# A transformer layer on one core: the causal mask moved from TensorE to VectorE's maximum pass, and a rearranged last unit

**Profile.** How to read it: one execution, slowest core, us unless ns; L and a number is a source line. 1 busy time by engine, 2 the same in 40 slices (tenths; PEclk the granted TensorE clock), 3 DMA queues, 4 the chain that set the end, 5 groups by cost and what they waited for, 6 DMA issues and landing times.

```text
span 1087.8 us, 19027 instructions
## 1 busy us (share of the span) xinstructions
PE 1046.8 (96%) x6738; PEld 917.8 (84%) x6738; DVE 719.7 (66%) x1489; ACT 658.6 (61%) x1448; POOL 749.5 (69%) x654
## 2 busy tenths in 40 slices
PE   3999999999999999999999999999999999999996
PEld 3888888888878888888988888898888889888885
DVE  5867778778778766656665565666566556656575
ACT  3577656666665656656665566666556666656552
POOL 3826776767766575768678687867867877685751
PEclk9999999999999999999999999999999999999999
DMA  6221416212121211223332232332223232222112
GB/s 231 59 64 39 117 40 116 60 28 48 43 58 35 54 41 39 59 69 73 87 93 48 67 80 69 96 81 70 64 65 98 61 84 55 72 64 48 41 59 97
DMA packets 51629, 75.43 MB, mean 69 GB/s; under 512 B 12240, under 2 KB 29008, under 8 KB 51408
## 3 DMA queue, kind: packets, MB, share of 16 engines
q1 hardware_dynamic: 46144, 67.66, 23.7%
q0 software_dynamic: 5392, 6.56, 4.1%
HBM read 33.94 MB, written 10.90 MB: 41 GB/s over the span
## 4 chain that ended last, share of the span: by engine, by line
PE 79%; POOL 8%; DVE 4%; DMA 3%; ACT 3%; issue 2%; SPq 0%; DVEq 0%; POOLq 0%; ACTq 0%
PE ps L285 22%; PE ps L287 21%; PE ps L286 21%; PE ps L409 10%; PE ps L470 2%; DMA qs<-qb 2%; POOL qs L1526 2%; POOL qb L1529 2%; POOL qb L1525 2%; PE ps L399 1%; PE ps L482 1%; DMA fin_y<-token_sum 1%; DVE acc L1421 1%; POOL q_l L1073 1%; DVE nmax L1388 1%
## 5 line engine op out<-in xcount | busy, mean ns | idle before, releaser
L1525 POOL TENSOR_TENSOR qb<-qb,k_sb 128x512 f32<-128x512 f32 x128 | 170.9, 1336 | 236.3 <-DMA qs<-qb 235.9
L1388 DVE TENSOR_REDUCE nmax<-ps 128x1 f32<-128x128 f32 (+7 forms) x256 | 191.0, 752 | 63.9 <-PE ps L399 63.6
L959 ACT ACTIVATE prob<-ps,nmax 128x128 f32<-128x128 f32 (+7 forms) x256 | 190.3, 743 | 61.9 <-DVE nmax L1388 61.1
L970 ACT ACTIVATE ptd_h<-ps 128x128 fp32r<-128x128 f32 (+3 forms) x256 | 108.7, 436 | 191.1 <-PE ps L409 190.6
L1397 DVE TENSOR_TENSOR ptd_l<-ps,ptd_h 128x128 fp32r<-128x128 f32 (+3 forms) x256 | 124.6, 487 | 84.3 <-ACT ptd_h L970 81.4
L1529 POOL TENSOR_TENSOR qb<-qb,qs 128x512 f32<-128x512 f32 x128 | 165.8, 1295 | 19.0 <-POOL qs L1526 1.0
L409 PE MATMUL ps<-k_sb,prob 128*128 128x128 f32 x1152 | 172.7, 274 | 6.2 <-DVE ptr_l L1397 3.9
L1526 POOL TENSOR_TENSOR qs<-qs,k_sb 128x512 f32<-128x512 f32 x128 | 172.9, 1351 | 0.0
L409 PEld LDWEIGHTS ps<-k_sb,prob 128*128 128x128 f32 x1152 | 132.8, 141 | 18.5 <-issue 7.3
L285 PE MATMUL ps<-k_h,q_h 128*128 128x512 f32 (+3 forms) x384 | 140.9, 367 | 4.1 <-ACT prob L959 3.6
L1421 DVE SCALAR_TENSOR_TENSOR acc<-ps,rinv,acc 128x256 f32<-128x256 f32 x256 | 111.1, 476 | 33.9 <-PE ps L287 33.9
(11 more groups left out here) (175 smaller groups left out, 2668.5 us busy)
## 6 DMA issues: line engine op xcount, KB each, us to landing
qs<-qb SPq DMA_DIRECT2D x256, 128.0 KB
ew<-epack SPq DMA_DIRECT2D x16, 768.0 KB, 4.3
rqk<-wqk SPq DMA_DIRECT2D x16, 256.0 KB, 3.0
xt<-x SPq DMA_DIRECT2D x4, 512.0 KB, 5.0
rv<-wvp SPq DMA_DIRECT2D x8, 256.0 KB, 3.3
ro<-wop SPq DMA_DIRECT2D x16, 128.0 KB, 2.3
token_table<-xn SPq DMA_DIRECT2D x4, 512.0 KB, 4.7
token_sum<-token_table SPq DMA_DIRECT2D x1, 2048.0 KB, 9.1
```

The source lines that it names most:

```text
L959: act.activation(prob[:, t % 2, 0:w], score[t % 2][:, 0:w], ACT.Exp, bias=nmax[:, t:t + 1], accum_out=rsum[:, t:t + 1]).then_inc(exp_done, 1)
L970: act.activation(turned(0, t, j0, w), src, ACT.Copy).then_inc(pth_done, 1)
L1388: dve.tensor_reduce(nmax[:, t:t + 1], score[t % 2][:, 0:(t + 1) * P], AX.X, ALU.max, negate=True).then_inc(max_done, 1)
L1525: pool.tensor_tensor(qb[:, i, :], qb[:, i, :], cos_sb[:, c], ALU.mult).then_inc(rope_a, 1)
```

**Starting point.**

| what | before |
|---|---|
| time, median of 3 runs | 1086.73 us (1086.23 to 1088.49) |
| the profiled execution's own time | 1089.67 us |
| its span | 1087.8 us |
| TensorE busy | 1046.8 us (96%), 6738 matmuls |
| VectorE busy | 719.7 us (66%) |
| ScalarE busy | 658.6 us (61%) |
| GpSimd busy | 749.5 us (69%) |
| maximum pass (VectorE), all 256 | 191.0 us, mean 752 ns; 683 ns for 512 columns |
| reciprocal of 128x4 (VectorE) | 171 ns |

**Computes.**

```python
q, k = rope(x @ wq.T + bq), rope(x @ wk.T + bk)
attn = einsum('bihd,bjhd->bhij', q, k) / sqrt(128)
attn = where(triu(ones(s, s), k=1), -inf, attn)      # causal mask
o = einsum('bhij,bjhd->bihd', softmax(attn), v)
out = x + o @ wo.T + bo + residual + experts(xn) + shared(xn)
```

**Change tried.** The mask matmul is left out. A tile `maskr` of 1024 columns holds zeros, and the mask in its last 128 columns. VectorE's reduction is replaced by one instruction that adds `maskr` to the scores, negates them, writes them back to PSUM, and gives the minimum; the exponential then reads them with scale -1. In the last unit the second weighted sum is made in two column halves with copies, subtractions and output projections of their own, and the token sums have four buffers, all loaded at once when the experts are done; their additions have other places in VectorE's order.

```diff
             def scores(n, t):
-                    three(pe, dst[:, j], (q_h[s][:, i], q_l[s][:, i]), (k_h[s][:, j], k_l[s][:, j]), True, c < t // 4)
-                pe.matmul(dst[:, t * P:(t + 1) * P], maskb[:, 0:P], maskb[:, P:2 * P], start=False,
-                          stop=True).then_inc(s_done, 1)
+                    ins = three(pe, dst[:, j], (q_h[s][:, i], q_l[s][:, i]), (k_h[s][:, j], k_l[s][:, j]), True, True)
+                ins.then_inc(s_done, 1)
...
             def maxes(n, t):
-                dve.tensor_reduce(nmax[:, t:t + 1], score[t % 2][:, 0:(t + 1) * P], AX.X, ALU.max,
-                                  negate=True).then_inc(max_done, 1)
+                w = (t + 1) * P
+                dve.tensor_tensor_reduce(out=score[t % 2][:, 0:w], in0=score[t % 2][:, 0:w], in1=maskr[:, SEQ - w:SEQ],
+                                         scale=-1.0, scalar=3e38, op0=ALU.add, op1=ALU.min,
+                                         accum_out=nmax[:, t:t + 1]).then_inc(max_done, 1)
...
             def exps(n, t):
-                act.activation(prob[:, t % 2, 0:w], score[t % 2][:, 0:w], ACT.Exp, bias=nmax[:, t:t + 1],
+                act.activation(prob[:, t % 2, 0:w], score[t % 2][:, 0:w], ACT.Exp, bias=nmax[:, t:t + 1], scale=-1.0,
...
+            def weighted_part(u, h):
+                if h:
+                    pe.wait_ge(ptl_done, NTG * u + NTG)
+                else:
+                    pe.wait_ge(ptl_done, NTG * u + 8)
+                    pe.wait_ge(vl_done, 4 * (u // 2) + 4)
+                bank = take("PW" if h else "PV", u, 1)
+                d = slice(u % 2 * DK, (u % 2 + 1) * DK)
+                last = 5 + 2 * h
+                for j in range(last + 1):
+                    o = slice((2 * h + (j == last)) * P, (2 * h + 2) * P)
...
+                    ins = three(pe, bank[:, o], (v_h[:, j, d], v_l[:, j, d]), pt, j == 0, j == last)
+                ins.then_inc(pv_done, 1)
...
-            for g in range(8, NTG):
-                turn(UNITS - 1, g)
-            outproj(UNITS - 1, 0, 0)
-            outproj(UNITS - 1, 0, 1)
-            weighted(UNITS - 1, 1, range(8))
-            outproj(UNITS - 1, 1, 0)
-            outproj(UNITS - 1, 1, 1)
+            u = UNITS - 1
+            turn(u, 8)
+            turn(u, 9)
+            outproj(u, 0, 0)
+            outproj(u, 0, 1)
+            weighted_part(u, 0)
+            turn(u, 10)
+            turn(u, 11)
+            outproj(u, 1, 0)
+            weighted_part(u, 1)
+            outproj(u, 1, 1)
...
                 if n == UNITS - 2:
                     sp.wait_ge(scattered, 16 * EXPERTS)
-                    sp.dma_start(fin_y[:, :, :], y_t[0]).then_inc(yin, 16)
+                    for q in range(NG):
+                        sp.dma_start(fin_y[q][:, :, :], y_t[q]).then_inc(yin[q], 16)
...
             for n in range(UNITS):
...
-                add_rest(n, 0)
                 maxes(n, 3)
...
-                add_rest(n, 1)
+                add_rest(n, 0)
                 maxes(n, 5)
...
-                add_rest(n, 2)
                 maxes(n, 7)
                 turned_lo(n, 6)
                 turned_lo(n, 7)
+                add_rest(n, 1)
                 out_lo(n, 0)
...
             u = UNITS - 1
+            add_rest(u, 2)
+            dve.wait_ge(yadd_done, 3)
+            add_out(u, 0, 0)
+            add_out(u, 0, 1)
+            out_lo_part(u, 0)
             turned_lo(u, 10)
             turned_lo(u, 11)
             add_rest(u, 3)
             recips(u, 1)
-            add_out(u, 0, 0)
-            add_out(u, 0, 1)
-            out_lo(u, 1)
+            dve.wait_ge(yadd_done, 4)
             add_out(u, 1, 0)
+            out_lo_part(u, 1)
             add_out(u, 1, 1)
```

More of the change, by code:

```diff
@@ L104, in layer @@
         ident, cos_sb, sin_sb = k_sb[:, C_ID:C_ID + P], k_sb[:, C_COS:C_COS + SEQ], k_sb[:, C_SIN:C_SIN + SEQ]
-        maskb = sb("maskb", [P, 2 * P], BF16)
+        maskb = sb("maskb", [P, P], BF16)
+        maskr = sb("maskr", [P, SEQ], BF16)
         cols_sb = sb("cols_sb", [P, 2 * KC])
@@ L160, in layer @@
             eth, eh = sb("eth", [P, P], where=ex), sb("eh", [P, P], where=ex)
+        with ExitStack() as fn:
+            fin_y = [sb(f"fin_y{q}", [P, GT, DM], where=fn) for q in range(NG - 1)]
         sb("router_end", [P, 3328])
@@ L185, in layer @@
         ptr = [sb(f"ptr_{s}", [P, GT, CH], F32R) for s in "hl"]
-        fin_y = sb("fin_y", [P, GT, DM])
+        fin_y.append(sb(f"fin_y{NG - 1}", [P, GT, DM]))
         cbc, ones = sb("cbc", [P, DM]), sb("ones", [P, P])
@@ L196, in layer @@
         wts_out, trash_out = sem("wts_out"), sem("trash_out")
-        cnt_out, cnt_in, yin, stored = sem("cnt_out"), sem("cnt_in"), sem("yin"), sem("stored")
+        cnt_out, cnt_in, stored = sem("cnt_out"), sem("cnt_in"), sem("stored")
+        yin = [sem(f"yin{q}") for q in range(NG)]
         vec_step = sem("vec_step")
@@ L205, in layer @@
         swh_ready, swl_ready, maskb_ready, bqs_ready = sem("swh_ready"), sem("swl_ready"), sem("maskb_ready"), sem("bqs_ready")
+        zeros_ready, maskr_ready = sem("zeros_ready"), sem("maskr_ready")
         tanh_ready, shh_ready, shl_ready = sem("tanh_ready"), sem("shh_ready"), sem("shl_ready")
@@ L264, in emptied @@
                 return ol_done, 2 * n + i + 1
+            if k == "PW":
+                return ol_done, 2 * n + 3
             if k == "OP":
@@ L434, in weighted @@
                     ins.then_inc(pv_done, 1)
+            def weighted_part(u, h):
[9 more added lines that the diff above has]
+                    o = slice((2 * h + (j == last)) * P, (2 * h + 2) * P)
+                    if j < 4:
+                        pt = [ptr[i][:, j, o] for i in range(2)]
+                    else:
+                        pt = [ptd[i][:, j - 4, P + o.start:P + o.stop] for i in range(2)]
+                    ins = three(pe, bank[:, o], (v_h[:, j, d], v_l[:, j, d]), pt, j == 0, j == last)
+                ins.then_inc(pv_done, 1)
             def outproj(u, c, i2):
@@ L438, in outproj @@
                     return
+                if u == UNITS - 1 and c == 1:
+                    pe.wait_ge(ol_done, 2 * u + 2 + i2)
+                elif i2 == 0:
+                    pe.wait_ge(ol_done, 2 * u + c + 1)
                 if i2 == 0:
-                    pe.wait_ge(ol_done, 2 * u + c + 1)
                     pe.wait_ge(wol_done, head_of(u) + 1)
@@ L736, in _ @@
                     sp.wait_ge(scattered, 16 * EXPERTS)
-                    sp.dma_start(fin_y[:, :, :], y_t[0]).then_inc(yin, 16)
-            for q in range(NG):
+                    for q in range(NG):
+                        sp.dma_start(fin_y[q][:, :, :], y_t[q]).then_inc(yin[q], 16)
+            for q in range(2):
                 sp.wait_ge(yadd_done, q + 1)
[L740 to L743, removed]
+                sp.dma_start(out_t[q], acc[:, GT * q:GT * (q + 1), :]).then_inc(stored, 16)
+            sp.wait_ge(yadd_done, NG)
             sp.wait_ge(add_done, 4 * (UNITS - 1) + 2)
@@ L809, in mask_hi @@
                 act.wait_ge(id_in, 16)
-                act.activation(maskb[:, :], k_sb[:, C_ID:C_MASK + P], ACT.Copy).then_inc(maskb_ready, 1)
+                act.activation(maskb[:, :], k_sb[:, C_ID:C_ID + P], ACT.Copy).then_inc(maskb_ready, 1)
+                act.wait_ge(zeros_ready, 1)
+                act.activation(maskr[:, SEQ - P:SEQ], k_sb[:, C_MASK:C_MASK + P], ACT.Copy).then_inc(maskr_ready, 1)
             def shared_w(i):
@@ L976, in out_hi, with out_hi_part @@
                 act.activation(oh[c][:, :], rbank("PV", u, c), ACT.Copy).then_inc(oh_done, 1)
+            def out_hi_part(u, h):
+                act.wait_ge(pv_done, 2 * u + 2 + h)
+                o = slice(2 * h * P, (2 * h + 2) * P)
+                act.activation(oh[1][:, o], rbank("PW" if h else "PV", u, 1)[:, o], ACT.Copy).then_inc(oh_done, 1)
             def expert_tanh(n):
@@ L1061, in _ @@
                     v_hi(act, n, 3)
+                if n == UNITS - 1:
+                    out_hi_part(n, 0)
                 turned_hi(n, 10)
             turned_hi(UNITS - 1, 11)
-            out_hi(UNITS - 1, 1)
+            out_hi_part(UNITS - 1, 1)
         def rope_lo(eng, m, i):
@@ L1171, in _ @@
             dve.memset(zcol[:, :], 0.0).then_inc(zero_ready, 1)
+            dve.memset(maskr[:, :], 0.0).then_inc(zeros_ready, 1)
             stats(0, 0)
@@ L1387, in maxes @@
                 dve.wait_ge(s_done, TILES * n + t + 1)
-                dve.tensor_reduce(nmax[:, t:t + 1], score[t % 2][:, 0:(t + 1) * P], AX.X, ALU.max,
-                                  negate=True).then_inc(max_done, 1)
+                if n == 0 and t == 0:
+                    dve.wait_ge(maskr_ready, 1)
+                w = (t + 1) * P
+                dve.tensor_tensor_reduce(out=score[t % 2][:, 0:w], in0=score[t % 2][:, 0:w], in1=maskr[:, SEQ - w:SEQ],
+                                         scale=-1.0, scalar=3e38, op0=ALU.add, op1=ALU.min,
```

(12 more changed lines are left out.)

**Effect.** The kernel now needs 2.4% less time.

The changed kernel takes 1061.64 us (median of 4 runs, 1060.11 to 1063.4) against 1087.61 us of the kernel before in the same comparison: a ratio of 0.976, with a 95% interval of 0.9745 to 0.9775, so 26.0 us less (24.5 to 27.7). The profiled execution took 1061.38 us.

A forecast was written before the change was run, and what follows sets the result against it. The prediction took TensorE alone to set the pace in the middle of the kernel. From 1086.7 us it took 28 for the masks and 4 for the end, near 1055, and put 1056 us, range 1048 to 1073.

The forecast's parts named there:

- TensorE sets the pace, so its work becomes time: Mid-kernel TensorE is busy 299.60 of 300 us, VectorE 178.94; work leaving TensorE shortens the run unless VectorE becomes the wait.
- A mask costs 0.13 us, 33 us for 256, 28 counted: On TensorE, each of 256 removed mask matmuls is worth about 0.13 us, 33 us together, of which 28 were counted.
- The 5 us taken off for new waits on exponentials: Estimated cut from 33 to 28 us: with about 1 us less matmul time per unit, TensorE sometimes waits for exponentials.
- VectorE's pass costs the same plus a short read-out: On VectorE, 684 ns against 683 for 512 columns, plus a 0.1 to 0.2 us read-out: 25 to 50 us in all.
- The case of a pass of twice the time: New pass needs twice the reduction's time: VectorE gains some 190 us, TensorE stalls, end near 1100 us; slower given 0.07.
- The end gives 4 us: At the kernel's end, four buffers remove VectorE's 3.28 us wait for GpSimd's token sum; with the half-width sum, 4 us.
- The half-width weighted sum: In the last unit, it shortens the last copy and subtraction by some tenths of a us, within the 4 us.
- the rounding up to 1056: The terms summed to near 1055 us; the forecast was put at 1056.

**Why the prediction was right in direction and size, with the mask sized too high.**

The main cause is the mask matmuls that left TensorE. With the mask alone moved to VectorE the kernel took 1065.03 us instead of 1087.28: 22.3 us (19.6 to 24.5), of 26.0 for the whole change. In the middle TensorE is busy 299.60 of 300 us before and 299.68 after, and a unit shrinks from 32.01 and 32.07 us to 31.23 and 31.21.

- **TensorE sets the pace, so its work becomes time: right.** What each removed mask took from TensorE's timeline appears in the unit period.
- **A mask costs 0.13 us, 33 us for 256, 28 counted: the step that missed; 22.3 measured.** The 0.13 was read at one place, where a product of three matmuls follows the mask, and multiplied by all 256. Four or five of the eight masks of a unit cost that much. Two or three stand ahead of transposes, and there a mask costs 0.05 to 0.07 us: the late start behind the transposes is paid with and without it. One stands ahead of a projection and costs 0.09. With mask matmuls put back ahead of transposes only, two in a unit, the unit grew by 0.14 us, 0.07 for each. In all a unit gains about 0.82 us, which would be 26 us in 32 units. Part of the rest was lost where TensorE stands waiting. At the third unit's last maximum the traces are only 0.41 us apart (162.63 and 162.22 us) where 2.5 would be due, and in the two units up to there TensorE's waits came to 1.4 us before and 2.2 after. The unit with the routing on VectorE took 35.24 us before and 35.17 after: in the changed kernel two of its VectorE instructions were held up beside GpSimd, by 1.1 us each, in the kernel before only one of them, and TensorE stood up to 1.92 us for VectorE there, against 1.08 before. How the remainder divides is not shown, as the traces are single executions.
- **The 5 us taken off for new waits on exponentials: the wrong reason.** In sum TensorE's waits for exponentials did not grow: for the scores and the transposes they were 3.6 and 0.9 us before, 2.4 and 1.0 after. One of the two longer units in the middle of the changed kernel does show such a wait, of 0.21 us, but the kernel before has longer units of this kind too. That the discount led towards the measured size was luck.
- **VectorE's pass costs the same plus a short read-out: right in the durations.** 691 ns for 512 columns against 683, and 142 ns for the read-out, 36.3 us in all (25 to 50 were forecast). As time of VectorE it is less: in the timeline the next instruction often starts together with the read-out (both at 1042.04 us in the last unit), and VectorE's busy time over the whole span rises only from 719.7 to 726.5 us. The case of a pass of twice the time, with an end near 1100 us, did not occur.
- **The end gives 4 us: right.** With the last unit alone rearranged and the masks left on TensorE the kernel gained 3.8 us (1083.47 against 1087.28), and on top of the moved mask 3.4 (1065.03 to 1061.64). In the kernel before, TensorE stood 3.87 us behind VectorE, which stood 3.28 us behind GpSimd's sum of tokens, which had stood 6.37 us for the load into the one buffer. With four buffers and the new places VectorE's four additions wait for nothing; the two were not tried apart. The half-width weighted sum was counted for some tenths; what it gives is open: with the sum joined again the kernel took 1062.09 us in the median, 0.45 more, but its traced execution had a longer end. The waits of GpSimd and TensorE in the kernel before:

```profile
1065.73 2.37 POOL L1625 TENSOR_TENSOR fin_y<-fin_y,cbc 128x1024 f32<-128x1024 f32 x1 [6.37 <-DMA fin_y<-token_sum]
...
1071.24 1.20 PE L409 MATMUL ps<-k_sb,prob 128*128 128x128 f32 x7 [3.87 <-DVE ptr_l L1397]
```

The predicted 1056 us was 5.6 below the measured 1061.64. The mask's term accounts for about that much, 28 minus 22.3; the smaller differences (the end, the rounding up to 1056, and a kernel before of 1087.61 us in the comparison instead of 1086.7) nearly cancel.

**What to carry to other kernels.**

The price of a small matmul among others is read from the start of the one before it to the start of the second behind it, at each kind of neighbour, and checked with the period of the repeated unit before it is multiplied. A gain on the limiting engine counts only in the stretches where that engine is the limit. Effects of a few tenths of a us in a unit are read from the period of that unit, as totals can shift by 2 us through collisions elsewhere.

**What the runs showed of the hardware.**

- Two VectorE instructions with two operands in SBUF were held up by a GpSimd instruction that had started before them: the weight subtraction of 128x256 took 0.42 us alone and 1.51 us beside GpSimd's rope products, and the bias sum 0.47 and 1.54. In the kernel before the bias sum started 0.05 us ahead of GpSimd (336.51 against 336.56 us): it took 0.47 us, and GpSimd's product 1.57 instead of 1.29. The Trainium skill, page "SBUF — State Buffer", section "Who interferes with whom", says that a VectorE instruction with two SBUF inputs contends with a GpSimd instruction that reads SBUF. The trace agrees: the slow ones end 0.3 us behind the GpSimd instruction that they met (332.66 against 332.38 us, and 334.09 against 333.82).
- The granted clock fell behind a short wait of TensorE: with the last weighted sum in one piece, after a wait of 2.52 us that ended at 1051.94 us, it was 0.50 from 1053.50 to 1056.70 us, the lower of its two levels (1.2 GHz, where the other is 2.4). In the kernel before, a wait of 3.87 us that ended at 1071.24 us was followed by a clock of 0.50 from 1072.60 to 1075.80 us and by starts of 256-column matmuls 0.21 us apart, where 0.12 is usual. In the changed kernel, whose longest wait there was 1.02 us, the clock stayed at 1.00 up to 1054 us. So a removed wait at the end can give back more than its own length.
- The first matmul behind transposes holds up its successor: 0.31 us from its start to the next instead of 0.23 for 512 columns, and the mask in bfloat16 had the same effect on the product behind it (0.20 instead of 0.11 for 256 columns).
